# Chunk buffers by order of release, statistics ahead of norms, earlier first weight sums, and part of the subtractions on GpSimd

## The edit

Chunks get their buffer from a table: seven chunks from number 24 on take the buffers of chunks 17, 19, 21, 18, 20, 22, 23, in that order, and later ones follow in turn. For pairs 12 to 19 A = E - O is computed by GpSimd, behind the accumulations of the next pair. A tile's statistics stand apart from its norm, with other work between them, and ScalarE computes the reciprocal root of one tile ahead of the bf16 copy of the tile before; ScalarE executes one small activation at its start. The first weight sums of h1 in each pass stand ahead of the last gate product. In the last layer norm the statistics of the first 512 columns are taken with the first half, and norm and store are done in two halves of columns. The diff, cut:

```diff
+NGA = 12
+def chunk_buffers():
+    b = [i % NSTG for i in range(2 * NJ)]
+    for i, old in zip(range(24, 31), (17, 19, 21, 18, 20, 22, 23)):
+        b[i] = b[old]
+    for i in range(31, 2 * NJ):
+        b[i] = b[i - NSTG]
+    return b
...
+    subs = [(k, j) for k, j in subs if k == "B" or j < NGA]
...
# VectorE
         def diffs(j):
...
-            v.drain()
-            v.tensor_sub(e[:], e[:], o[:]).then_inc(s_sub, 1)
+            if j < NGA:
+                v.drain()
+                v.tensor_sub(e[:], e[:], o[:]).then_inc(s_sub, 1)
...
+        def tile_stats(n):
+            v.drain()
+            stats(n, x1f[n % 3])
         def norm(n):
             y1 = x1f[n % 3][:]
-            v.drain()
-            stats(n, x1f[n % 3])
             v.wait_ge(s_rstd, n + 1)
...
+        lo("A", 9)
         p_odd(2)
         p_odd(3)
-        for j in (9, 10, 11):
-            lo("A", j)
+        lo("A", 10)
+        lo("A", 11)
...
         take(1, 4, 0)
+        tile_stats(0)
         take(2, 5, 1)
+        tile_stats(1)
         norm(0)
         norm(1)
+        prep(15, False)
         take(3, 5, 0)
-        prep(15)
+        lo("A", 15)
+        tile_stats(2)
+        tile_stats(3)
         norm(2)
         norm(3)
         for n, M in ((4, 6), (8, 8), (12, 10)):
...
             take(n, M, 1)
+            tile_stats(n)
             snapq(M + 1)
             norm(n)
...
# VectorE, the gate's blocks
             for j in range(NOG):
                 n = p * NOG + j
                 og, b = og_of(j), j // 2
+                if j == NOG - 1:
+                    wsum(p * 2 * HST)
                 v.wait_ge(s_silu, n + 1)
                 v.wait_ge(s_pw2, n + 1)
...
-            wsum(p * 2 * HST)
...
# VectorE, the last layer norm
                     v.tensor_add(y[tl][:, cols], y[tl][:, cols], z)
+                    v.drain()
+                    v.bn_stats(bsw[:, tl, 6 * dh:6 * dh + 6], y[tl][:, cols])
                     if dh == 1:
...
-                        stats(n, y[tl])
+                        v.bn_aggr(m[:, 0:2], bsw[:, tl, :]).then_inc(s_var, 1)
                         v.wait_ge(s_rstd, n + 1)
-                        v.tensor_scalar(y[tl], y[tl], mv[n % 2][:, 0:1], mv[n % 2][:, 3:4],
-                                        ALU.subtract, ALU.mult).then_inc(s_yn, 1)
+                        for h in range(2):
+                            hc = slice(h * 512, (h + 1) * 512)
+                            v.tensor_scalar(y[tl][:, hc], y[tl][:, hc], m[:, 0:1], m[:, 3:4],
+                                            ALU.subtract, ALU.mult).then_inc(s_yn, 1)
# ScalarE
+        s.activation(warm[:], eps[:], AF.Copy)
...
-        finish(0)
-        finish(1)
+        rstd(0)
+        rstd(1)
+        x1_bf16(0)
+        x1_bf16(1)
...
# GpSimd
+        def diff_a(j):
+            e, o = chunk(2 * j), chunk(2 * j + 1)
+            g.wait_ge(s_acc[stg_of[2 * j]], adds(2 * j))
+            g.wait_ge(s_acc[stg_of[2 * j + 1]], adds(2 * j + 1))
+            g.wait_ge(s_sub, sub_no["B", j - 1])
+            g.tensor_sub(e[:], e[:], o[:]).then_inc(s_suba, 1)
         for i in range(2 * NJP, 2 * NJ):
             accumulate(i)
+            if i % 2 and i // 2 > NGA:
+                diff_a(i // 2 - 1)
+        diff_a(NJ - 1)
```

More of the change, by code:

```diff
@@ L108, in build_nc @@
     s_sub = sem("s_sub")
+    s_suba = sem("s_suba")
     s_lo = sem("s_lo")
@@ L144, in build_nc @@
     eps = sb("eps", [128, 1], F32)
+    warm = sb("warm", [128, 1], F32)
+    bsw = sb("bsw", [128, NTP, 12], F32)
     scl = sb("scl_sb", [128, 4 * NOG], F32)
@@ L218, in bank, with lands, adds, chunk @@
         return pp[n % 8 // 2][:, (n % 2) * 512:(n % 2 + 1) * 512]
+    stg_of = chunk_buffers()
+    def lands(i):
+        return 16 * sum(stg_of[u] == stg_of[i] for u in range(i + 1))
+    def adds(i):
+        return 16 * sum(stg_of[u] == stg_of[i] for u in range(2 * NJP, i + 1))
+    def chunk(i):
+        return stg[stg_of[i]]
     def og_of(k):
@@ L475, in ready @@
             if i < 2 * NJP:
-                v.wait_ge(s_xld[i % NSTG], 16 * (i // NSTG + 1))
+                v.wait_ge(s_xld[stg_of[i]], lands(i))
             else:
-                v.wait_ge(s_acc[i % NSTG], 16 * ((i - 2 * NJP) // NSTG + 1))
+                v.wait_ge(s_acc[stg_of[i]], adds(i))
         def diffs(j):
-            e, o = stg[2 * j % NSTG], stg[(2 * j + 1) % NSTG]
+            e, o = chunk(2 * j), chunk(2 * j + 1)
             if j < ND:
@@ L487, in diffs @@
             if ("B", j - 1) in sub_no:
-                p = stg[(2 * j - 1) % NSTG]
+                p = chunk(2 * j - 1)
                 v.wait_ge(s_hi, split_no["O", j - 1])
@@ L492, in diffs @@
             ready(2 * j + 1)
-            v.drain()
-            v.tensor_sub(e[:], e[:], o[:]).then_inc(s_sub, 1)
+            if j < NGA:
+                v.drain()
+                v.tensor_sub(e[:], e[:], o[:]).then_inc(s_sub, 1)
         def lo(k, j):
-            src = stg[(2 * j + (k in "OB")) % NSTG]
+            src = chunk(2 * j + (k in "OB"))
             dst = xl[k][j] if k == "E" else xl[k][j % RING]
@@ L604, in vector_program @@
             take(n + 1, M + 1, 1)
+            tile_stats(n + 1)
             if M < 10:
@@ L608, in vector_program @@
             take(n + 2, M, 0)
+            tile_stats(n + 2)
             if M < 10:
@@ L612, in vector_program @@
             take(n + 3, M + 1, 0)
+            tile_stats(n + 3)
             norm(n + 3)
@@ L683, in vector_program @@
                         for tl in range(NTP):
-                            v.wait_ge(s_out[tl], 16 * p)
+                            v.wait_ge(s_out[tl], 32 * p)
                     v.drain()
@@ L713, in vector_program @@
                     v.tensor_add(y[tl][:, cols], y[tl][:, cols], z)
+                    v.drain()
+                    v.bn_stats(bsw[:, tl, 6 * dh:6 * dh + 6], y[tl][:, cols])
                     if dh == 1:
                         n = NT + p * NTP + tl
+                        m = mv[n % 2]
                         v.drain()
-                        stats(n, y[tl])
+                        v.bn_aggr(m[:, 0:2], bsw[:, tl, :]).then_inc(s_var, 1)
                         v.wait_ge(s_rstd, n + 1)
-                        v.tensor_scalar(y[tl], y[tl], mv[n % 2][:, 0:1], mv[n % 2][:, 3:4],
-                                        ALU.subtract, ALU.mult).then_inc(s_yn, 1)
+                        for h in range(2):
+                            hc = slice(h * 512, (h + 1) * 512)
+                            v.tensor_scalar(y[tl][:, hc], y[tl][:, hc], m[:, 0:1], m[:, 3:4],
+                                            ALU.subtract, ALU.mult).then_inc(s_yn, 1)
     def scalar_program(s):
@@ L727, in hi @@
                 if i < 2 * NJP:
-                    s.wait_ge(s_xld[i % NSTG], 16 * (i // NSTG + 1))
+                    s.wait_ge(s_xld[stg_of[i]], lands(i))
                 else:
-                    s.wait_ge(s_acc[i % NSTG], 16 * ((i - 2 * NJP) // NSTG + 1))
+                    s.wait_ge(s_acc[stg_of[i]], adds(i))
+            elif k == "A" and j >= NGA:
+                s.wait_ge(s_suba, j - NGA + 1)
             else:
@@ L738, in hi @@
             dst = xh[k][j] if k == "E" else xh[k][j % RING]
-            s.activation(dst[:, :], stg[i % NSTG][:], AF.Copy).then_inc(s_hi, 1)
+            s.activation(dst[:, :], chunk(i)[:], AF.Copy).then_inc(s_hi, 1)
         def hi_pair(j, whole=True):
@@ L768, in scalar_program, with x1_bf16 @@
         s.wait_ge(s_eps, 1)
-        def finish(n):
-            rstd(n)
+        s.activation(warm[:], eps[:], AF.Copy)
+        def x1_bf16(n):
             s.wait_ge(s_x1n, n + 1)
@@ L798, in scalar_program @@
             hi_pair(j)
-        finish(0)
-        finish(1)
+        rstd(0)
+        rstd(1)
+        x1_bf16(0)
+        x1_bf16(1)
         hi_pair(15)
-        finish(2)
-        finish(3)
+        rstd(2)
+        rstd(3)
+        x1_bf16(2)
+        x1_bf16(3)
         for n, M in ((4, 6), (8, 8), (12, 10)):
@@ L806, in scalar_program @@
                 hi_pair(M + 10)
-            finish(n)
+            rstd(n)
+            x1_bf16(n)
+            rstd(n + 1)
             if M < 10:
                 hi_pair(M + 11, False)
-            finish(n + 1)
+            x1_bf16(n + 1)
+            rstd(n + 2)
             if M < 10:
                 hi("A", M + 11)
-            finish(n + 2)
-            finish(n + 3)
+            x1_bf16(n + 2)
+            rstd(n + 3)
+            x1_bf16(n + 3)
         def gelu(a, r, src, og, l):
@@ L826, in scalar_program @@
                 elif p > 0:
-                    s.wait_ge(s_yn, p * NTP)
+                    s.wait_ge(s_yn, 2 * p * NTP)
                 s.wait_ge(s_pw1, n + 1)
@@ L858, in load_chunk @@
             if i >= NSTG:
-                j, o = divmod(i - NSTG, 2)
+                j, o = divmod(max(u for u in range(i) if stg_of[u] == stg_of[i]), 2)
```

(23 more changed lines are left out.)

## What the kernel has to compute

```python
conv = jnp.fft.irfft(fx * ff, n=pad, axis=-1)[:, :, L - 1:L - 1 + seq]   # L = 2048 taps, along the sequence
x = _layernorm(x + conv)
h = silu(x @ w1 * s1) * (x @ w2 * s2)      # 1024 -> 4096, ternary weights
h = gelu(h @ h1 * s3)                      # 4096 -> 4096
h = gelu(h @ h2 * s4)                      # 4096 -> 4096
x = _layernorm(x + h @ w3 * s5)            # 4096 -> 1024
```

## Baseline

| | before |
|---|---|
| median of 3 runs | 2495.04 us |
| profiled execution, its own time | 2494.96 us |
| span of its slowest core | 2493.4 us |
| TensorE busy | 2450.2 us (98%) |
| VectorE busy | 1195.9 us (48%) |
| ScalarE busy | 435.3 us (17%) |
| GpSimd busy | 208.5 us (8%) |
| mean granted TensorE clock, 8 cores | 0.994 to 0.995 |

### Profiler output for the unedited kernel

How to read it: one execution, slowest core, us unless ns; L and a number is a source line. 1 busy time by engine, 2 the same in 40 slices (tenths; PEclk the granted TensorE clock), 3 DMA queues, 4 the chain that set the end, 5 groups by cost and what they waited for, 6 DMA issues and landing times.

```text
span 2493.4 us, 30202 instructions; the slowest of 8 cores (2487.3 to 2493.4 us)
## 1 busy us (share of the span) xinstructions
PE 2450.2 (98%) x11296; PEld 1107.0 (44%) x11296; DVE 1195.9 (48%) x1880; ACT 435.3 (17%) x603; POOL 208.5 (8%) x383
## 2 busy tenths in 40 slices
PE   8989999999999999999999999999999999999998
PEld 3434444444444444444444444444444444444443
DVE  7786333344545574454515323354454755445415
ACT  4332211111111111111100111021111111111100
POOL 0110000000000000000110000000000000000100
PEclk9999999999999999999999999999999999999999
DMA  6995444454455555555496444455555555555591
GB/s 185 218 222 138 111 76 76 70 91 85 86 91 86 86 91 86 85 90 88 85 184 146 82 77 77 69 85 93 85 86 91 86 86 90 87 85 89 93 198 68
DMA packets 86798, 255.98 MB, mean 103 GB/s; under 512 B 24432, under 2 KB 24560, under 8 KB 86656
## 3 DMA queue, kind: packets, MB, share of 16 engines
q0 software_dynamic: 54464, 198.27, 47.1%
q1 hardware_dynamic: 32048, 55.71, 7.4%
q10 hardware_dynamic: 144, 0.07, 0.0%
HBM read 413.40 MB, written 20.97 MB: 174 GB/s over the span
## 4 chain that ended last, share of the span: by engine, by line
PE 90%; DVEq 3%; DVE 2%; another core or an unknown queue 2%; DMA 1%; issue 1%; ACT 0%; SPq 0%; ACTq 0%; POOLq 0%
PE pp L389 62%; PE pp L348 18%; PE pp L412 7%; DVEq L500 1%; PE pp L244 1%; PE pp L245 1%; PE pp L246 1%; DMA stg<-x 1%; DVEq L493 1%; DVEq L490 1%; DMA Fst<-Ft 1%; DVE xlA L501 0%; DVE stg L494 0%; DVEq L545 0%
## 5 line engine op out<-in xcount | busy, mean ns | idle before, releaser
L389 PE MATMUL pp<-R,ws 128*128 128x512 bf16 x5120 | 1151.4, 380 | 6.4 <-DVE ws L626 6.4
L389 PEld LDWEIGHTS pp<-R,ws 128*128 128x128 bf16 x5120 | 501.8, 98 | 614.6 <-issue 13.9
L389 PE MATMUL pp<-R,wq 128*128 128x512 bf16 x2048 | 483.8, 379 | 0.0
L623 DVE TENSOR_TENSOR ws<-wq 128x512 bf16<-128x512 bf16 x256 | 108.5, 424 | 698.9 <-PE pp L389 475.3
L348 PE MATMUL pp<-Rx,wq 128*128 128x512 bf16 x2048 | 442.4, 379 | 0.0
L348 PEld LDWEIGHTS pp<-Rx,wq 128*128 128x128 bf16 x2048 | 200.4, 98 | 241.6
L389 PEld LDWEIGHTS pp<-R,wq 128*128 128x128 bf16 x2048 | 200.4, 98 | 241.6
L931 POOL DMA_DIRECT2D wq<-h x256 | 135.1, 528 | 1428.5 <-PE pp L389 1367.2
L672 DVE SCALAR_TENSOR_TENSOR R<-pp,scl_sb,tb 128x1024 bf16<-128x1024 f32 x64 | 82.2, 1284 | 297.3 <-PE pp L348 290.8
L840 ACT ACTIVATE tb<-pp 128x512 f32<-128x512 f32 x64 | 38.3, 598 | 1061.3 <-PE pp L389 1061.3
L412 PE MATMUL pp<-R 128*128 128x512 bf16 x1024 | 221.5, 379 | 0.8 <-DVE tb L711 0.8
(11 more groups left out here) (96 smaller groups left out, 1258.1 us busy)
## 6 DMA issues: line engine op xcount, KB each, us to landing
wq<-h POOLq DMA_DIRECT2D x256, 512.0 KB, 5.3
wq<-w POOLq DMA_DIRECT2D x64, 512.0 KB, 5.5
stg<-x SPq DMA_DIRECT2D x40, 512.0 KB, 7.3
R<-w POOLq DMA_DIRECT2D x32, 512.0 KB, 28.2
stg<-x POOLq DMA_DIRECT2D x24, 512.0 KB, 9.8
x1f<-x1f SPq DMA_DIRECT2D x16, 512.0 KB, 3.2
Rf<-x1f SPq DMA_DIRECT2D x16, 512.0 KB, 25.0
out<-Rf SPq DMA_DIRECT2D x16, 512.0 KB, 2.6
```

The costliest lines, as they stand in the source:

```text
L389: mm = t.matmul(bank(7 * rr + j), w[:, b * 128:(b + 1) * 128], R[:, a, 4 * q + b, :], start=q == 0 and b == 0, stop=q == 3 and b == 3)
L623: v.tensor_add(e[:, 0:512], quad(0, 1), quad(3, 4))
```

## Timing with the edit

New time over old: 0.992, so faster.

The changed kernel takes 2475.12 and 2475.59 us, against 2495.51 us (median of 4, 2494.32 to 2496.19) for the kernel before: the ratio is 0.992, with a 95% interval of 0.9896 to 0.9944.

What follows compares the result with a forecast made beforehand. TensorE, busy 98% of the span, was taken to bound the kernel; 6.4 us at h1, 12 in the convolution and 1 at the end sum to about 19 us, so 2495 becomes 2476 us, range 2468 to 2488.

Steps and rivals of the forecast that it cites:

- All 6.4 us back: Start of h1 in each pass: forming the first weight sums one gate block earlier recovers TensorE's two 3.2 us waits entirely.
- 12 of the 22 us: Convolution between 100 and 200 us: 103 matmuls are missing, 22 us, from waits and clock; 12 us were expected back.
- that chunk's late transfer: Convolution: an accumulating transfer landing after 10.88 us, its buffer free late, stalls VectorE before E - O; an earlier-freed buffer helps.
- the transfers' load would set a new pace: Convolution: with the DMA engines' share already 0.87, a chunk's load and accumulation set a new pace, limiting the gain.
- Eight subtractions of 1.2 us also leave VectorE: Convolution: eight subtractions of 1.2 us leave VectorE, contributing to the 12 us expected there.
- The slower way: Eight late pairs: VectorE stalls some 4 us each at A's low half, 32 us lost, about 2508 us; slower, chance 0.04.
- The end: Last tile's path: one statistics half, 0.69 us, leaves it and its store is halved, about 1 us gained.

## Looking back

### Why the time fell by what was forecast, and why the terms were not what was forecast

The main cause of the measured gain is h1's first weight sums: moved ahead of the gate's last product in each pass, they are worth about 10 of 19 us. Applied alone to the old kernel they shortened the two stages of h1 and h2 by 5.1 and 5.0 us on one core, all that the whole change gained there, and the whole span by 9.7 us for the median core (2480.2 against 2489.9 us). The rest is the convolution (6.5 us on the slowest core, 6.2 by the medians of eight), the start (1.8 and 1.4) and the end (0.7 and 0.8).

The forecast of 2476 us met the measured 2475, but by luck, since errors cancel: the terms forecast at 6.4, 12 and 1 us came to 10.1, 6.5 and 0.7, and 1.8 us came from a place that had no term.

- **"All 6.4 us back" at the start of h1 was too small:** 10.1. The place and the mechanism were right: VectorE's sums now lie under the last gate block, and TensorE's wait for ws fell from 6.4 to 0.4 us. Mis-sized was the price of a wait. Behind a wait of 3.2 us TensorE was granted 0.50 of its clock (1.2 GHz), and the next 20 matmuls took 6.2 and 7.4 us on the slowest core instead of 4.5, so a wait cost some 5 us and not 3.2. The forecast had counted the clock in the convolution, but not here.
- **"12 of the 22 us" of the convolution was too large:** 6.5 on the slowest core, where TensorE's waits for x1f, xlO and snap fell by 6.6 us, from 16.4 to 9.8. (The 22 us themselves are 21 at the 0.216 us per matmul of the traces, against the 0.214 assumed.) Two of its parts worked. With the old buffers put back alone the median core took about 5.5 us longer and VectorE's stall of over 11 us was back; the forecast had named that chunk's late transfer as the root. With statistics and norms in their old order alone it took about 7 us longer. These losses must not be added up: each was taken out of the finished kernel. That the transfers' load would set a new pace did not show: the DMA engines' share between 100 and 200 us fell from 0.87 to 0.79, and in the changed kernel run again the last 11 us of the chain behind TensorE's longest wait there held work of VectorE and ScalarE and no transfer.
- **"Eight subtractions of 1.2 us also leave VectorE" was the step that failed.** They left, but VectorE's low parts, which read two operands from SBUF, stood still while GpSimd subtracted: sixteen of them took 32.4 us instead of 19.6, 12.8 us more, where 8.6 had left with seven subtractions. With the subtractions put back on VectorE every low part took 1.2 us again, and the kernel was no slower: 2471.3 against 2473.05 us by the runs, 2467.3 against 2469.8 by the median core. The Trainium skill, "SBUF — State Buffer", section "Who interferes with whom", says that a VectorE instruction with two SBUF inputs contends with a GpSimd instruction that reads SBUF, and that whoever comes second blocks; the trace agrees, with a VectorE operation of 1.23 us stretched to 3.19 and ending 1.08 us after GpSimd's.
- **The slower way, VectorE stalling some 4 us at A's low half in each late pair,** showed in small: 6.2 us in five waits, the longest 3.6. Its price of 2508 us was also too low by its own terms: 2495 + 32 - 7 is 2520, and 2508 comes out only with all of the 12 us kept, not with part of them gone.
- **The end, "about 1 us", was nearly right:** 0.7, of which 0.6 is the half of the statistics that left the chain.
- **Missed:** ScalarE's small activation at its start. Before, its function table was loaded (1.28 us) only after the first chunk had landed at 7.8 us; after, it was loaded at 1.6 us while ScalarE waited for that chunk, and TensorE began 1.8 us sooner (11.8 to 10.0 on the slowest cores, 11.6 to 10.2 by the medians). That part was not run alone; on the slowest core 0.55 us of it came from the chunk, which landed sooner.

Still open is TensorE's last wait in the convolution, 5.3 us for x1f, with about 12 matmuls at the lower clock behind it. With GpSimd's subtractions back on VectorE it is still 2.5 to 4.3 us; what holds that rest was not tried.

### What to carry to other kernels

Price a wait of the engine that bounds the kernel by the stage around it and not by the wait alone: here 6.4 us of waits were 10.1 us of time, since the clock fell behind them. Work moved to another engine must be able to run beside what stays: look for operations of the relieved engine that stretch while the other works, and compare the stretch (12.8 us here) with what left (8.6). When a forecast of several terms comes true in sum, check each stage by landmarks in the trace before believing the terms.

### What the runs showed of the hardware that was not expected

GpSimd's subtraction of 128x1024 float32 took 2.34 us at best against VectorE's 1.22, and where the two engines met, each waited for the other to finish (3.37 and 3.19 us). The same idle time of TensorE, 3.2 us in front of the same 20 matmuls, had three prices: on thirteen of sixteen occasions these matmuls took 1.3 to 1.7 us longer than the 4.48 us without a wait, on two 2.8 and 2.9 us, and on one not longer at all. On the slowest core the two waits so cost 4.9 and 6.1 us. Why they differ was not tried.
